# Shared expert in blocks of 512 tokens inside a written-out expert loop, and stored rows turned back on TensorE

## The diff under test

The routing stage drops the shared expert. ScalarE, not VectorE, normalises a tile; ScalarE's scaled and shifted turned tile now stays in `hT` for all 2048 tokens, and TensorE turns it back into a PSUM bank, from which ScalarE copies the row that is stored. GpSimd's two operations on the row and the two modulation rows that they needed (`sm`) are gone. The shared expert is computed from `hT` in four blocks of 512 tokens, cut into 20 units (three "U", two "Z" a block), one after every third expert from expert 2 to expert 59. The expert loop is written out for all 64 experts on TensorE, ScalarE and VectorE, with all waits on constants; gathered rows and scaled rows have eight buffers in place of four, and a scatter is issued two experts later. Each expert's third up product and second down product take the full 128 columns or rows, with `ehT` padded by zeros. The attention's loop over groups is written out on the four engines as well.

```diff
+ROWS, LAG = 8, 2
 LN_EPS, RMS_EPS, HYP_EPS, MAX_NORM = 1e-5, 1e-6, 1e-7, 0.99
 L1_SCALE = float((128 + DR) ** -0.5)
-MOD_ROWS = ((0, 2), (0, 5), (1, 2), (1, 5), (1, 3), (1, 4))
+MOD_ROWS = ((0, 2), (0, 5), (1, 2), (1, 5))
...
+        shared_units = [(k, b, j) for b in range(4) for k, j in (("U", 0), ("U", 1), ("U", 2), ("Z", 0), ("Z", 1))]
+        unit_of = {2 + 3 * n: unit for n, unit in enumerate(shared_units)}
         ring = att[:, 0:RING * WE].rearrange("p (u n) -> p u n", u=RING)
-        ring2 = att[0:I2, RING * WE:RING * (WE + M)].rearrange("p (u n) -> p u n", u=RING)
+        ring2 = att[:, RING * WE:RING * (WE + M)].rearrange("p (u n) -> p u n", u=RING)
...
         gm = sb("gm", [P, 4, B, M])
-        sm = sb("sm", [P, 2, B, M])
         Wff = sb("Wff", [P, KT, M])
...
         hrow, zero = two(0, M), big[:, 512:768]
-        actA, actB, actT = two(768, 384), two(1536, 384), two(2304, 384)
+        shA, shB, shZ = big[:, 3072:3584], big[:, 3584:4096], big[:, 5632:6144]
+        shT = big[:, 4096:5632].rearrange("p (c q) -> p c q", c=3)
...
-        xe = big[:, 7680:8704].rearrange("p (u n) -> p u n", u=4)
+        xe = vbig[:, 0:ROWS, 0:M]
         xeT, eg, eh, ehT = two(8704, M), two(9216, M), two(9728, M), two(10240, M)
-        ys = big[:, 10752:11776].rearrange("p (u n) -> p u n", u=4)
...
-                with pe.Fori(0, G - 1) as g:
+                for g in range(G):
                     for b in range(B):
-                        group(g, b, False)
-                for b in range(B):
-                    group(G - 1, b, b == B - 1)
+                        group(g, b, g == G - 1 and b == B - 1)
...
-            for n in range(2, 6):
+            for n in range(2, 4):
                 modulation_rows(n)
...
-            def shared_out(t, u):
-                pe.wait_ge(s_shf, t + 3)
-                pe.wait_ge(s_zf, t + 1)
-                for c in range(3):
-                    last = mm(OTp[:, 0:M], actT[:, u, c * P:(c + 1) * P], sw2[:, c, :], start=(c == 0), stop=(c == 2))
-                last.then_inc(s_z, 1)
...
-                pe.wait_ge(s_po, t + 1)
+                if t:
+                    pe.wait_ge(s_place, 2 * t - 1)
...
-                    last = mm(mis[:, 0:E], hTs[:, u, k, :], gateT[:, k, :], start=(k == 0), stop=(k == KT - 1))
+                    last = mm(mis[:, 0:E], hT[:, k, t * P:(t + 1) * P], gateT[:, k, :], start=(k == 0), stop=(k == KT - 1))
                 last.then_inc(s_lg, 1)
-                pe.wait_ge(s_shf, t + 2)
-                for w in range(2):
-                    for c in range(3):
-                        for k in range(KT):
-                            last = mm(shb[:, w * 512 + c * P:w * 512 + (c + 1) * P], sw13[:, k, w, c * P:(c + 1) * P],
-                                      hTs[:, u, k, :], start=(k == 0), stop=(k == KT - 1))
-                last.then_inc(s_sh, 1)
+                pe.wait_ge(s_hrow, t + 2)
+                for k in range(KT):
+                    last = tr(OTp[:, u * M + k * P:u * M + (k + 1) * P], hT[:, k, t * P:(t + 1) * P], ident[:])
+                last.then_inc(s_hp, 1)
                 if behind >= 1:
                     positions(t - 1)
                 if behind >= 2:
                     slot_sums(t - 2, u)
-                if behind >= 1:
-                    shared_out(t - 1, 1 - u)
...
-                    last = tr(ptp[v][:, k * P:(k + 1) * P], xe[:, w % 4, k * P:(k + 1) * P], ident[:])
+                    last = tr(ptp[v][:, k * P:(k + 1) * P], xe[:, e % ROWS, k * P:(k + 1) * P], ident[:])
...
-                for c, o in ((2, sco[v][0:64 + I2, P:2 * P]), (0, sco[v][:, 0:P]), (1, sco[v][:, 2 * P:3 * P])):
+                for c, o in ((2, sco[v][:, P:2 * P]), (0, sco[v][:, 0:P]), (1, sco[v][:, 2 * P:3 * P])):
                     for k in range(KT):
-                        last = mm(o, ring[:, u, k * UP + c * P:k * UP + min(c * P + P, UP)], xeT[:, v, k * P:(k + 1) * P],
+                        last = mm(o, ring[:, u, k * UP + c * P:k * UP + c * P + P], xeT[:, v, k * P:(k + 1) * P],
                                   start=(k == 0), stop=(k == KT - 1))
...
-                mm(outs[v][:, 0:M], ehT[0:I2, v, P:2 * P], ring2[:, u, :], start=False, stop=True).then_inc(s_y, 1)
-
-            def expert_group(r, first=False, last=False):
-                for u in range(RING):
-                    e = r * RING + u
-                    up(e, u % 2, u, r)
-                    if not (last and u == RING - 1):
-                        turn_rows(e + 1, u + 1, r * (RING // 4) + (u + 1) // 4 + 1)
-                    if not (first and u == 0):
-                        down(e - 1, (u + 1) % 2, (u - 1) % RING)
-
-            pe.wait_ge(s_zf, NT + 1)
-            pe.wait_ge(s_shf, NT + 2)
+                mm(outs[v][:, 0:M], ehT[:, v, P:2 * P], ring2[:, u, :], start=False, stop=True).then_inc(s_y, 1)
+
+            def shared(kind, b, j):
+
+                block = slice(b * 512, (b + 1) * 512)
+                if kind == "U":
+                    pe.wait_ge(s_shf, 3 * b + j)
+                    pe.wait_ge(s_zf, 2 * b)
+                    for w in range(2):
+                        for k in range(KT):
+                            last = mm(shp[w], sw13[:, k, w, j * P:(j + 1) * P], hT[:, k, block], start=(k == 0), stop=(k == KT - 1))
+                    last.then_inc(s_sh, 1)
+                else:
+                    pe.wait_ge(s_shf, 3 * b + 3)
+                    for a in range(2):
+                        t = 2 * j + a
+                        for c in range(3):
+                            last = mm(shp[j][:, a * M:(a + 1) * M], shT[:, c, t * P:(t + 1) * P], sw2[:, c, :],
+                                      start=(c == 0), stop=(c == 2))
+                    last.then_inc(s_z, 1)
+
+            pe.wait_ge(s_sws, 16)
+            pe.wait_ge(s_sw2, 16)
             pe.wait_ge(s_slot, 1)
-            turn_rows(0, 0, 1)
-            expert_group(0, first=True)
-            with pe.Fori(1, E // RING - 1) as r:
-                expert_group(r)
-            expert_group(E // RING - 1, last=True)
+            turn_rows(0)
+            for e in range(E):
+                up(e, e % 2, e % RING, e // RING)
+                if e + 1 < E:
+                    turn_rows(e + 1)
+                if e:
+                    down(e - 1, (e - 1) % 2, (e - 1) % RING)
+                if e in unit_of:
+                    shared(*unit_of[e])
             down(E - 1, 1, RING - 1)
...
-                act.wait_ge(s_sh, t + 1)
                 for k in range(KT):
-                    last = af(hTs[:, u, k, :], ptp[u][:, k * P:(k + 1) * P], ACT.Identity,
+                    last = af(hT[:, k, t * P:(t + 1) * P], ptp[u][:, k * P:(k + 1) * P], ACT.Identity,
...
-            def shared_copy(t):
-                act.wait_ge(s_z, t + 3)
-                af(zall[:, t, :], OTp[:, 0:M], ACT.Copy).then_inc(s_zf, 1)
-
+            def row_normalised(t):
+                act.wait_ge(LNS["D"]["turned"], t + 1)
+                af(xn[:, t % 2, :], X[:, t, :], ACT.Identity, bias=t16[:, 1, t:t + 1],
+                   scale=t16[:, 2, t:t + 1]).then_inc(LNS["D"]["xn"], 1)
+
+            def stored_row(t):
+                u = t % 2
+                act.wait_ge(s_hp, t + 1)
+                act.wait_ge(s_hst[u], t // 2 * 16 + 16)
+                af(hrow[:, u, :], OTp[:, u * M:(u + 1) * M], ACT.Copy).then_inc(s_hrow, 1)
+
+            act.wait_ge(LNS["D"]["var"], 2)
+            row_normalised(0)
+            row_normalised(1)
             turned_copy(0)
             for t in range(NT):
                 u = t % 2
                 act.wait_ge(s_lm, t + 1)
                 af(prob[:, u, :], mis[:, 0:E], ACT.Exp, bias=lmax[:, u:u + 1], accum_out=lsum[:, u:u + 1]).then_inc(s_ex, 1)
-                act.wait_ge(s_sh, t + 3)
-                act.wait_ge(s_shf, t + 1)
-                af(actA[:, u, :], shb[:, 0:384], ACT.Tanh, scale=0.5).then_inc(s_sact, 1)
                 if t + 1 < NT:
                     turned_copy(t + 1)
-                if t:
-                    shared_copy(t - 1)
-            shared_copy(NT - 1)
+                if t + 2 < NT:
+                    row_normalised(t + 2)
+                stored_row(t)
...
+            def scaled(e):
                 act.wait_ge(s_y, e + 1)
-                if isinstance(e, int):
-                    if e >= 4:
-                        act.wait_ge(s_add[w % 2], 16 * (e // 2 - 1))
-                    gate = slots[:, 1, e:e + 1]
-                else:
-                    act.wait_ge(s_add[w % 2], e * 8 - (16 + 8 * (w % 2)))
-                    gate = slots[:, 1, bass.ds(e, 1)]
-                settle(act, s_passed)
-                af(ys[:, w, :], (OTp, mis)[w % 2][:, 0:M], ACT.Copy, scale=gate).then_inc(s_ys, 1)
+                if e >= ROWS:
+                    act.wait_ge(s_add[e % 2], 16 * ((e - ROWS) // 2 + 1))
```

(199 more changed lines are left out.)

## The computation

```python
def _L1_ffn_ref(x, gate_w, w1, w2, w3, sw1, sw2, sw3):   # 2048 tokens, 64 experts, top 6, capacity 128
    ...
    scores = jax.nn.softmax(xf @ gate_w.T, axis=-1)
    gate_vals, idx = jax.lax.top_k(scores, TOPK)
    ...
    buf = buf.at[fe, pos].set(ft.astype(jnp.int32), mode='drop')   # tokens of each expert's 128 slots
    xe = xpad[buf]
    h = jax.nn.silu(jnp.einsum('ecd,eid->eci', xe, w1)) * jnp.einsum('ecd,eid->eci', xe, w3)   # 176 hidden
    ye = jnp.einsum('eci,edi->ecd', h, w2)
    ...
    routed = (op * gate_vals.reshape(-1)[:, None]).reshape(N, TOPK, D).sum(axis=1)
    z = jax.nn.silu(xf @ sw1.T) * (xf @ sw3.T) @ sw2.T             # shared expert, 352 hidden
    return (routed + z).reshape(Bb, Tt, D)
...
h = _layernorm(x, axis=-1) * (1 + cb) + sb
x = x + gb * _L1_ffn_ref(h, ...)
```

## Where the time went without the edit

| | |
|---|---|
| time, median of 3 runs | 2274.8 us (2273.8 to 2282.37) |
| profiled execution: own time; span | 2268.73 us; 2266.9 us |
| busy: TensorE matmul, VectorE, ScalarE, GpSimd | 2046.8, 1107.1, 908.1, 1017.3 us |
| granted clock of TensorE, mean | 0.966 |
| chain that ended last | PE 51%, issue 19%, POOL 17%, DVE 6%, DMA 4%, ACT 2% |
| bytes moved | 86.85 MB |

### Its profile

One profiled execution on the slowest core, in us unless ns is written; L12 is line 12 of the kernel. 1 busy time (PEld: TensorE's weight loads), 2 busy tenths in 40 slices (PEclk: granted clock), 3 DMA queues, 4 the chain that ended last, 5 costly groups with the idle time before them and its releaser, 6 DMA issues.

```text
span 2266.9 us, 31433 instructions
## 1 busy us (share of the span) xinstructions
PE 2046.8 (90%) x9802; PEld 1283.2 (57%) x9802; DVE 1107.1 (49%) x2519; ACT 908.1 (40%) x2179; POOL 1017.3 (45%) x855
## 2 busy tenths in 40 slices
PE   8799999999999999997679999999999997988884
PEld 5555555555555556565445555555555556876662
DVE  4633433333343334344665656556656564763335
ACT  2143434344334334345444544444444442223331
POOL 1244444454545363602165443454435502667773
PEclk9899999999999999999689999999999998999997
DMA  6000000000000000000000000000000005029996
GB/s 226 10 1 1 22 0 2 0 22 1 2 1 22 1 1 0 1 28 0 0 1 1 1 1 1 1 2 1 1 1 1 1 15 177 20 69 241 244 243 172
DMA packets 47418, 86.85 MB, mean 38 GB/s; under 512 B 7728, under 2 KB 34352, under 8 KB 46640
## 3 DMA queue, kind: packets, MB, share of 16 engines
q1 hardware_dynamic: 34992, 68.26, 8.8%
q0 software_dynamic: 12288, 16.79, 4.4%
HBM read 67.86 MB, written 17.17 MB: 38 GB/s over the span
## 4 chain that ended last, share of the span: by engine, by line
PE 51%; issue 19%; POOL 17%; DVE 6%; DMA 4%; ACT 2%; SPq 1%; POOLq 0%; DVEq 0%; ACTq 0%
PE sco L465 13%; PE ps L517 10%; PE ps L506 7%; PE ps L450 6%; PE ps L540 5%; POOL big L1247 3%; POOL rtv L1245 3%; POOL rtv L1243 3%; POOL rtv L1241 3%; DMA routed_sum<-big,toku 3%; POOL routed_sum L1351 2%; PE ps L426 2%; PE ps L521 1%; PE ps L529 1%; POOL big L1344 1%
## 5 line engine op out<-in xcount | busy, mean ns | idle before, releaser
L1241 POOL TENSOR_TENSOR rtv<-big,att 128x512 f32<-128x512 f32 (+1 forms) x134 | 170.9, 1275 | 693.6 <-ACT big L746 682.3
L506 PEld LDWEIGHTS ps<-ident,big 128*128 128x128 f32 x2304 | 273.3, 141 | 191.2 <-issue 142.4
L740 ACT ACTIVATE big<-rtv,nmax 128x128 f32<-128x128 f32 (+7 forms) x256 | 198.1, 774 | 383.8 <-DVE nmax L935 383.8
L506 PE MATMUL ps<-ident,big 128*128 128x128 f32 x2304 | 328.0, 275 | 15.4 <-ACT big L740 10.6
L960 DVE COPY PTs<-ps 128x512 f32<-128x512 f32 x216 | 147.7, 684 | 359.8 <-PE ps L506 359.3
L465 PE MATMUL sco<-hT,big 128*128 128x512 f32 (+3 forms) x768 | 297.3, 508 | 17.0 <-issue 16.5
L517 PE MATMUL ps<-PTs,att 128*128 128x512 f32 x576 | 294.8, 593 | 0.0
L740 ACT ACTIVATE big<-Ss,nmax 128x128 f32<-128x128 f32 (+7 forms) x256 | 197.9, 773 | 185.8 <-DVE nmax L935 184.8
L935 DVE CUSTOM_DVE_ANT_0 rtv<-sco,rtv 128x128 f32<-128x128 f32 (+7 forms) x256 | 192.8, 753 | 110.9 <-PE sco L465 109.6
L935 DVE CUSTOM_DVE_ANT_0 Ss<-sco,rtv 128x128 f32<-128x128 f32 (+7 forms) x256 | 191.3, 747 | 64.5 <-PE sco L465 49.8
L465 PEld LDWEIGHTS sco<-hT,big 128*128 128x128 f32 x768 | 130.5, 193 | 136.0 <-issue 113.9
(11 more groups left out here) (200 smaller groups left out, 2942.1 us busy)
## 6 DMA issues: line engine op xcount, KB each, us to landing
att<-in_we SPq DMA_DIRECT2D x64, 496.0 KB, 3.9
routed_sum<-big SPq DMA_DIRECT2D x2, 2176.0 KB, 16.6
vbig<-routed_sum SPq DMA_DIRECT2D x8, 512.0 KB, 8.6
big<-in_wmod SPq DMA_DIRECT2D x2, 1536.0 KB, 8.5
att<-in_we SPq DMA_DIRECT2D x64, 48.0 KB, 4.2
att<-in_wq SPq DMA_DIRECT2D x4, 640.0 KB, 4.0
h_rows<-big SPq DMA_DIRECT2D x17, 128.0 KB, 1.7
X<-in_x SPq DMA_DIRECT2D x1, 2048.0 KB, 12.0
```

The source lines that it names most:

```text
L506: last_ = tr(ptp[c % 2][:, h * P:(h + 1) * P], Pr[:, i % 2, h, j * P:(j + 1) * P], ident[:])
L740: af(Pr[:, i % 2, j, 0:(i + 1) * P], Ss[c % 2][:, 0:(i + 1) * P], ACT.Exp, scale=-1.0, bias=nmax[:, c % 2:c % 2 + 1], accum_out=rsum[:, i ...
L1241: gp.tensor_tensor(r[lo:P, 0, :], q[lo:P], rope[lo:P, 0, w], ALU.mult).then_inc(s["ropem"], 1)
```

## On the chip

The edit saved 2.5% of the run time.

The changed kernel takes 2218.09 us (median of 4 runs, 2215.47 to 2225.81), the kernel before 2277.35 us (median of 4). The ratio is 0.9754, with a 95% interval of 0.9725 to 0.9782: faster by 2.5%. The profiled executions span 2213.7 us after and 2266.9 us before, 53.2 us apart.

A forecast was written before the change was run, and what follows sets the result against it. TensorE was taken to bound the attentions and, after the change, the expert loop. Attentions -25, modulation rows -3, routing -23 and expert loop +15 sum to -36 us, giving 2238 us, range 2206 to 2266 us.

The forecast's parts named there:

- Routing, forecast -23 us: Routing stage: shared expert and GpSimd's row path leave, a tile falls from 7.1 to 5.4 us, 13 of 16 profit.
- Attention, forecast -25 us: Both attentions, bounded by TensorE: writing the loop out removes 25 us of 30.7 us idle in six waits at loop ends.
- Expert loop, forecast +15 us: Expert loop: TensorE becomes the bound; 64 times 2.8 plus 62 us, less 0.2 us an expert, is 228 us, 15 more.
- The modulation rows, forecast -3 us: The modulation rows that GpSimd's stored row needed are dropped: 3 us off.
- The forecast's strongest case against: Written-out code starves TensorE while DMA queues are full: attentions gain nothing, loop grows 50 us, about 2298 us; slower 0.12.

## Review

### Why the change gained more than predicted, and where the steps were off

The main cause of the measured 2.5% is the routing stage, which fell from 155.2 to 114.0 us, 41.2 of the 53.2 us between the two profiled executions. Before, a tile of 128 tokens took 7.1 us because of a ring: VectorE normalised a tile, picked the experts, GpSimd spread the choices' values, summed the choices and then made the stored row in two steps, and only after that might VectorE normalise the next but one tile. The shared expert's products were a second bound right behind: with them TensorE had 6.6 us of work a tile. The change takes away both bounds. With GpSimd's row put back into the changed kernel the tile takes 7.10 us, routing 150.6 us and the kernel 2259.55 us, against 2218.09 us with the whole change. With the old kernel given the new path of the row alone, and the shared expert still in routing, the tile stops at 6.59 us on a TensorE that is never idle, routing takes 148.6 us and the kernel 2264.25 us, 10.7 us less than before. Both halves together let the tile fall to 4.40 us, where VectorE's own work is the bound. Either half alone takes only 4.6 or 6.6 of the 41.2 us off routing.

The prediction was 2238 us with a range of 2206 to 2266 us and a chance of 0.78 for faster. The time lies inside, and the direction was right; three terms of the sum were off, two of them in the same direction. That the sum is off by no more than routing is luck: the attentions' gain was put 9.0 us too high and the loop's cost 9.9 us too high, and the two nearly cancel.

- *Routing, forecast -23 us, measured -41.2 us.* The forecast took TensorE's products and the ring through GpSimd as one bound that leaves, which the two runs above bear out, and it rightly expected the first rows' stores to land late (the first took 11.1 us in both traces, the later ones 1.7 us). Its term was 13 tiles at 1.7 us, which is 22 us and not 23. Mis-sized was the new pace, 5.4 us a tile for a measured 4.40. VectorE's 5.2 us of busy time before, less its two operations on the shared expert (0.55 us each) and the normalisation (0.41 us), leave 3.7 us, so the forecast allowed 1.7 us for waiting; the wait for ScalarE's exponential is 0.47 us. From the first tile's top 8 to the last one's the stage took 116.0 us before and 77.3 us after, 38.7 of the 41.2 us. Behind the last tile another 2.8 us came off. VectorE's four operations on the shared expert's output (2.29 us each), which the change drops there, have no part in that: they began as the list of tokens was done (2014.6 us), and the first gather started at 2014.95 us.

- *Attention, forecast -25 us, measured -16.0 us.* The forecast read 30.7 us of idle time in six waits as the price of the loop's ends. Two of the six, 21.5 us, stand at the start of the attentions and remain. The four at loop ends held 9.2 us. A loop end cost more than its wait: set product against product, the two traces part at the four loop ends by 2.9, 3.8, 2.3 and 4.9 us, 13.9 of the 16.0 us, each within 18 us that hold the wait and the first products behind it.

  After two of the waits, of 1.91 and 2.83 us, the granted clock of the next stretch was 0.55 (585.4 to 589.0 us) and 0.50 (1522.0 to 1526.5 us), the lower of TensorE's two levels for all or most of it, and the first four score products took 1.86 and 2.07 us; written out, they take 1.03 us at 1.00. After the other two, of 1.89 and 2.55 us, it stayed at 1.00.

  No run writes out the attention alone, but where its loop stayed (the old kernel with the new path of the row) the attentions took 1634.4 us, and in the four profiled kernels that have it written out 1614.6 to 1617.0 us. The Trainium skill, "Runtime: NRT & Kernel Launch", section "Instruction fetch mechanics", states that a taken branch whose target is not at hand forces a fetch before execution goes on, while straight code is fetched ahead. The trace agrees as far as it goes: the four waits at branches are gone and none came in their place, and in the 6 us around each loop end (345 to 351 us is the first) the DMA record has two instruction fetches of 16 KiB on queue q8, which fetched 82 times in the whole span of 2266.9 us; around the same places of the written-out code it has none on q8. That the fetch is what the wait was for, no run here separates.

- *Expert loop, forecast +15 us, measured +5.1 us.* That TensorE would become its bound was right: it is busy 50.00 of 50 us after. The shared expert was forecast at 62 us in the loop's wider products, and its units take 12 x 3.43 + 8 x 2.59 = 61.9 us. Mis-sized was the saving of an expert: 0.2 us forecast, 0.37 us measured (2.79 to 2.42), 11 us in all. The forecast's 15 us were also counted from about 213 us (64 times 3.33 us; its own 210 would give 18), where the stage took 217.9, which is 5 us; and it left out the 6.2 us of the stage that are not TensorE's work, which offsets that. With the old operand sizes put back the loop took 23.4 us more, or 0.37 us an expert, so the full-size operands made that saving, and the constant waits, which the forecast named beside them, gave nothing that this run shows. Of the 0.37 us, the step from the product of 128 rows to the one of 48 holds 0.10 us and the step behind that one 0.20 us; the up products hold the rest. The Trainium skill, "TensorEngine Tiling (Array Packing)", section "Key Properties", states that a change of the tiling mode drains TensorE. A time lost on both sides of the 48-row product would fit that, but no run here shows that such a product is a change of mode: that the sizes cost the time is shown, why they do is not.

- *The modulation rows, forecast -3 us, not resolved.* The stage before the attentions took 0.7 us less, but three kernels without the two rows took 107.4, 108.1 and 109.6 us there, two with them 108.1 and 108.6 us, and the changed kernel with GpSimd's stored row and these rows put back 111.9 us.

The forecast's strongest case against, written-out code that starves TensorE while the DMA queues are full and attentions that gain nothing, did not come: with DMA 86 to 91% busy TensorE was busy all the time in the four windows of 50 us from 1970 to 2170 us.

Why moving 62 us of products cost only 5 us: TensorE needed 2.79 us an expert, 178.6 us for 64, and the old loop took 217.9 us, so 39 us were free; the full-size operands freed 24 us more. 62 us fill just that, and the loop ends up with 216.8 us of TensorE's work in 223.0 us. With the shared expert's units left out the new loop still takes 215.8 us, with DMA 95% busy and TensorE waiting for gathered rows: by these waits the transfers hold it there, so the moved products show with 7 us only.

### What to carry to other kernels

Where one engine is 93% busy and a ring of waits through another one takes the whole pace, both are bounds: count the ring's steps through each engine in order of its program, and the busy time of the first, and expect a change that lifts only one of them to stop at the other. Work that is moved should be set against the idle time of its new place, and that idle time can be made: operands padded to the full 128 rows and columns gave back 24 of the 62 us that were moved in. An idle time counted as "at loop ends" has to be counted by place first; two of six waits here were two thirds of it and had nothing to do with the loop. What a loop end costs is better read by setting the two traces product against product: the four waits were 9.2 us, the four ends 13.9 us.

### What the runs showed of the hardware that was not expected

In the run that put GpSimd's stored row back into the changed kernel (2259.55 us), TensorE's granted clock fell to a mean of 0.58 in routing, near the lower of its two levels, while TensorE worked in pieces with idle time before most of them:

```profile
1920.00:1970.00 50.00, 35.50 (x213) 30.31 (x210) 29.90 (x93) 7.74 (x28) 31.55 (x29) 0.58 0.06 19
```

The slot sums, 12 records, took 2.94 us there and 1.42 us at the full clock. It did not set the tile: the slot sums, for which GpSimd also waits, ended at 1945.60 us, 1.8 us before the pick that GpSimd waited for last, and the kernel before took the same 7.1 us at a clock of 1.00. In the changed kernel, which has about as much for TensorE in a tile but a tile of 4.40 us, the clock is 1.00.

GpSimd's scaling of a row took 1.45 us in the kernel before, where VectorE's compare over 768 elements (1968.32 to 1969.42 us) ran beside it, and 0.72 us in the run with GpSimd's row put back, where the compare had ended 0.7 us ahead. The sum of choices went the other way, from 0.91 to 1.62 us, as the order of the work put it beside the compare (1948.44 to 1949.72 us). In these two traces an operation's price on GpSimd went with what VectorE did at that moment.
